# A fused four-layer transformer kernel: order of the work in the slot rounds, and where the third feed-forward's gates are spread

## The reference, cut to the change

Four layers of attention and feed-forward follow one another on x (2 x 512 tokens of 128 channels, held as two chunks of 512). The change acts in the feed-forward of layer 2 and the slot attention of layer 3.

## Time and profile before

| | us |
|---|---|
| median of 3 runs | 501.39 (500.81 to 502.49) |
| the profiled execution: its own time | 504.31 |
| its span | 502.5 |
| TensorE busy / VectorE / ScalarE / GpSimd | 441.7 / 325.0 / 229.9 / 133.1 |
| share of the chain that ended last: PE / DVE / ACT | 58% / 22% / 7% |

### The profile page before, as it was taken

How to read it: one execution, slowest core, us unless ns; L and a number is a source line. 1 busy time by engine, 2 the same in 40 slices (tenths; PEclk the granted TensorE clock), 3 DMA queues, 4 the chain that set the end, 5 groups by cost and what they waited for, 6 DMA issues and landing times.

```text
span 502.5 us, 6071 instructions
## 1 busy us (share of the span) xinstructions
PE 441.7 (88%) x1944; PEld 272.9 (54%) x1944; DVE 325.0 (65%) x700; ACT 229.9 (46%) x391; POOL 133.1 (26%) x135
## 2 busy tenths in 40 slices
PE   5779988999997898899998959899569999889996
PEld 2447874655653575565665546578323333356663
DVE  1887625899988775876256274355235685678775
ACT  4045525667591444545411344333047576454442
POOL 0398900168778710017000015034200000000000
PEclk9999999999998899999598899799899999999998
DMA  8812100000002510000000801200100000000000
GB/s 300 326 48 65 47 3 0 0 2 1 0 0 68 195 33 0 2 0 0 1 0 4 307 5 50 64 18 18 50 0 1 0 0 1 1 1 0 1 21 22
DMA packets 10864, 20.82 MB, mean 41 GB/s; under 512 B 1460, under 2 KB 9143, under 8 KB 10306
## 3 DMA queue, kind: packets, MB, share of 16 engines
q1 hardware_dynamic: 10130, 19.38, 11.1%
q0 software_dynamic: 704, 1.06, 0.7%
HBM read 18.86 MB, written 2.91 MB: 43 GB/s over the span
## 4 chain that ended last, share of the span: by engine, by line
PE 58%; DVE 22%; ACT 7%; issue 6%; POOL 4%; DMA 2%; DVEq 0%; POOLq 0%; SPq 0%; PEldq 0%; ACTq 0%
PE ps L730 7%; PE ps L734 6%; PE ps L731 5%; PE ps L661 4%; PE ps L581 3%; PE ps L586 3%; PE ps L1074 2%; PE ps L1155 2%; PE ps L901 2%; PE ps L902 2%; PE ps L922 2%; POOL xT L525 2%; PE ps L797 2%; PE ps L571 2%; PE ps L743 1%
## 5 line engine op out<-in xcount | busy, mean ns | idle before, releaser
L730 PE MATMUL ps<-xnh,wh 128*128 128x512 f32 x112 | 49.9, 445 | 8.0 <-DVE arena L1810 6.7
L571 PE MATMUL ps<-w_base 128*128 128x512 bf16 x191 | 45.4, 379 | 0.0
L734 PE MATMUL ps<-xnl,wh 128*128 128x512 f32 x112 | 44.4, 396 | 0.0
L731 PE MATMUL ps<-xnh,wl 128*128 128x512 f32 x112 | 44.2, 395 | 0.0
L1316 ACT ACTIVATE hidh<-arena 128x512 fp32r<-128x512 f32 x40 | 25.2, 630 | 36.9 <-DVE arena L1819 30.7
L516 POOL TENSOR_TENSOR hidl<-arena,hidh 128x512 fp32r<-128x512 f32 x16 | 22.2, 1385 | 48.4 <-ACT hidh L1377 47.5
L661 PE MATMUL ps<-context,arena 128*128 128x144 f32 (+2 forms) x240 | 32.1, 285 | 0.3 <-DVE arena L1568 0.3
L730 PEld LDWEIGHTS ps<-xnh,wh 128*128 128x128 f32 x112 | 21.3, 190 | 19.5 <-issue 14.3
L571 PEld LDWEIGHTS ps<-w_base 128*128 128x128 bf16 x191 | 18.0, 98 | 24.5 <-issue 7.7
L661 PEld LDWEIGHTS ps<-context,arena 128*128 128x128 f32 (+1 forms) x240 | 29.9, 189 | 1.9 <-ACT arena L1244 1.3
L493 POOL TENSOR_TENSOR wl<-stage,wh 128x384 fp32r<-128x384 f32 x28 | 30.1, 1077 | 2.2
(11 more groups left out here) (305 smaller groups left out, 999.3 us busy)
## 6 DMA issues: line engine op xcount, KB each, us to landing
stage<-in_units SPq DMA_DIRECT2D x35, 192.0 KB, 4.3
arena<-in_w SPq DMA_DIRECT2D x1, 2464.0 KB, 9.0
w_heads<-in_heads SPq DMA_DIRECT2D x1, 1676.0 KB, 8.5
w_heads<-in_w SPq DMA_DIRECT2D x1, 1344.0 KB, 6.2
w_heads<-in_dft SPq DMA_DIRECT2D x1, 1280.0 KB, 5.9
sorted_x<-in_slots SPq DMA_DIRECT2D x1, 910.0 KB, 10.6
arena<-sorted_x SPq DMA_DIRECT2D x1, 585.0 KB, 4.5
w_a<-in_a SPq DMA_DIRECT2D x1, 580.0 KB, 9.0
```

Source lines behind the costliest of these rows:

```text
L571: mm(bank(b), idle_rows[:, 0:P], idle_rows[:, 4 * P:8 * P], start=True, stop=True)
L730: mm(o, unit_part(wh, u, n), hi, start=start, stop=False)
L731: mm(o, unit_part(wl, u, n), hi, start=False, stop=False)
L734: return mm(o, unit_part(wh, u, n), lo, start=False, stop=stop)
```

```diff
@@ -46,7 +46,7 @@
 TOP_DELAYS = 6
 GRU_ITERS = 3
 
-VALUES = [(0, 0), (0, 1), (1, 0), (0, 2), (1, 1), (1, 2)]
+VALUES = [(0, 0), (0, 2), (1, 0), (0, 1), (1, 2), (1, 1)]
 ARENA, CONTEXT = 10800, 4580
 
 ORDER = [(0, 1)] * 5 + [(1, 0)] + [(0, 1)] * 2
@@ -820,8 +820,12 @@
                         center(FFN_LN[i], second)
                     if i in (1, 3) and n == ENDS[i][second][0] - 1:
                         turn_gates(i, second)
+                    if i == 2 and n == 1:
+                        ranks()
                     if i == 2 and n == 2:
-                        ranks()
+                        keep_busy(14, 6)
+                    if i == 2 and n == 5:
+                        shared_gates()
                     if late and n == 2:
                         keep_busy(10, 5)
                     if n < N:
@@ -840,6 +844,9 @@
                         gates_out(n - 1)
                     if n >= 2:
                         down(n - 2)
+                    if i == 2 and n == 3:
+                        for c in range(B):
+                            turn_gates(i, c)
 
                     if i == 1 and n == ENDS[i][0][1] + 5:
                         center(FFN_LN[i] + 1, 0)
@@ -855,6 +862,7 @@
             def ranks():
 
                 need("sort")
+                keep_busy(3, 6)
                 pe.wait_ge(S["chosen"], 1)
                 pe.wait_ge(S["xrow"], 1)
                 below, every = (w("sort", n).bitcast(BF16) for n in ("below", "every"))
@@ -867,8 +875,6 @@
 
             def shared_gates():
 
-                for c in range(B):
-                    turn_gates(2, c)
                 for c in range(B):
                     pe.wait_ge(F["gT"], B * 2 + c + 1)
                     mm(bank(4 + c), selector("one8", E2, 2 * 8), gateT[0:2 * 8, c, :], start=True, stop=True).then_inc(F["bc"], 1)
@@ -923,6 +929,7 @@
                                  start=(k == 0), stop=(k == len(I2_TILES) - 1))
                     ins.then_inc(F["d"], 1)
 
+                keep_busy(6, 5)
                 turn_x(0)
                 for j in range(N + 2):
                     if j < N:
@@ -934,7 +941,7 @@
                     if 1 <= j < N + 1:
                         turn_h(j - 1)
                 for c in range(B):
-                    keep_busy(12 if c == 0 else 0, 3)
+                    keep_busy(26 if c == 0 else 0, 3)
                     pe.wait_ge(y_loaded[c], 16)
                     for q, t in enumerate(tiles_of(c)):
                         ins = tr(ps[:, 4 + c, q * P:(q + 1) * P], y_tok[:, t, :], ident)
@@ -1110,6 +1117,7 @@
                 s = A3
                 center(6, 0)
                 center(6, 1)
+                keep_busy(6, 3)
                 mean(6, 0)
 
                 def state(k):
@@ -1195,7 +1203,6 @@
                 logits(2, c)
             rows()
             ffn(2, late=False)
-            shared_gates()
             experts2()
             slots()
             ffn(3, late=True)
@@ -1314,26 +1321,32 @@
 
                             act.wait_ge(s["d"], z["d"] + m - 2)
                         nc.scalar.activation(hidh[:, m % 3, :], hid[:, m % 3, :], ACT.Copy).then_inc(s["hh"], 1)
+                    if i == 2 and n in (3, 5):
+                        shared_gates((n - 3) // 2)
                     if i == 1 and n == ENDS[i][0][1] + 5:
 
                         squares(FFN_LN[i] + 1, 0)
 
             def routed_rows():
 
-                act.wait_ge(S["rows"], 1)
-                nc.scalar.activation(xrow[:, :, 0:P], ps[:, 4:6, :].rearrange("p a (t c) -> p (a t) c", c=P), ACT.Copy).then_inc(S["xrow"], 1)
                 act.wait_ge(F["exp_in"], B * 3)
                 lg = logit[:, :, 0:E2]
                 nc.scalar.activation(lg, lg, ACT.Exp, scale=-1.0).then_inc(F["exp"], B)
+                act.wait_ge(S["rows"], 1)
+                nc.scalar.activation(xrow[:, :, 0:P], ps[:, 4:6, :].rearrange("p a (t c) -> p (a t) c", c=P), ACT.Copy).then_inc(S["xrow"], 1)
+
+            def shared_gates(part):
+
+                for c in range(B):
+                    if part == 0:
+                        act.wait_ge(F["gtp"], B * 2 + c + 1)
+                        nc.scalar.activation(gateT[0:2 * 8, c, :], bank(4 + c, rows=2 * 8), ACT.Copy).then_inc(F["gT"], 1)
+                    else:
+                        act.wait_ge(F["bc"], F_BASE[2]["bc"] + c + 1)
+                        nc.scalar.activation(su[:, c, :], bank(4 + c), ACT.Copy).then_inc(S["gbc"], 1)
 
             def experts2():
                 s, z, N = S, SLOT_BASE, SLOT_TILES
-                for c in range(B):
-                    act.wait_ge(F["gtp"], B * 2 + c + 1)
-                    nc.scalar.activation(gateT[0:2 * 8, c, :], bank(4 + c, rows=2 * 8), ACT.Copy).then_inc(F["gT"], 1)
-                for c in range(B):
-                    act.wait_ge(F["bc"], F_BASE[2]["bc"] + c + 1)
-                    nc.scalar.activation(su[:, c, :], bank(4 + c), ACT.Copy).then_inc(s["gbc"], 1)
 
                 def turned_x(j):
 
@@ -1434,6 +1447,10 @@
                 squares(6, 1)
                 deviation(6, 0)
 
+                def squared(k):
+                    act.wait_ge(s["slot"], k - 1)
+                    nc.scalar.activation(sq[:, k % B, :], slot[:, k % B, :], ACT.Square).then_inc(s["sq"], 1)
+
                 def root(k):
                     act.wait_ge(s["raw"], k + 1)
                     own(nc.scalar.activation(rstd[0:S2, k % B, :], bank(4 * (k % B) + 1, rows=S2), ACT.Ln, bias=RMS_EPS))
@@ -1471,6 +1488,9 @@
                     nc.scalar.activation(gs[:, k % B, :], gt[:, k % B, :], ACT.Tanh, bias=w("a3", "bih", 2, 3)).then_inc(s["n"], 1)
 
                 for k in range(0, HALVES, B):
+                    if k > 0:
+                        for c in range(B):
+                            squared(k + c)
                     root(k)
                     if k == 0:
                         deviation(6, 1)
@@ -1480,12 +1500,11 @@
                     for c in range(B):
                         sum_inverse(k + c)
                     nc.scalar.preload_act_table_set(SILU_SET)
-                    reset(k)
-                    update(k)
-                    reset(k + 1)
-                    candidate(k)
-                    update(k + 1)
-                    candidate(k + 1)
+                    for c in range(B):
+                        reset(k + c)
+                    for c in range(B):
+                        candidate(k + c)
+                        update(k + c)
                     nc.scalar.preload_act_table_set(EXP_SET)
 
                 squares(7, 0)
@@ -1826,7 +1845,7 @@
             def sort():
 
                 E = E2
-                lg, p = logit[:, :, 0:E], routed[2][:, :, 0:E]
+                lg = logit[:, :, 0:E]
                 key = taken[:, :, 0:E]
 
                 def per_token(ap):
@@ -1843,13 +1862,13 @@
                 v_.tensor_copy(xrow[:, :, P + 1].bitcast(U32), w("sort", "token").bitcast(U32)).then_inc(S["pos"], 1)
                 dve.wait_ge(F["exp"], B * 3)
                 own(v_.tensor_scalar(lg, lg, 1.0, None, ALU.add))
-                own(v_.reciprocal(p, lg))
-                own(v_.tensor_reduce(lmax[:, :], p, AX.X, ALU.max))
-                own(v_.tensor_tensor(key, p, per_token(lmax), ALU.is_equal))
+                own(v_.tensor_reduce(lmax[:, :], lg, AX.X, ALU.min))
+                own(v_.tensor_tensor(key, lg, per_token(lmax), ALU.is_equal))
                 own(v_.tensor_tensor(key, key, per_tile(w("sort", "rank")), ALU.mult))
                 own(v_.tensor_reduce(lsum[:, :], key, AX.X, ALU.max))
                 v_.tensor_tensor(chosen[:, 0:NT, :], key, per_token(lsum), ALU.is_equal).then_inc(S["chosen"], 1)
 
+                own(v_.reciprocal(lmax[:, :], lmax[:, :]))
                 own(v_.tensor_scalar(lmax[:, :], lmax[:, :], 1e-8, float(np.float32(1.0 - 1e-8)), ALU.max, ALU.min))
                 own(v_.tensor_scalar(lsum[:, :], lmax[:, :], 0.5, 1e-8, ALU.add, ALU.add))
                 own(v_.tensor_scalar(lsum[:, :], lsum[:, :], 0.5, 2.0, ALU.max, ALU.min))
@@ -2055,13 +2074,8 @@
 
                 def squares(k):
 
-                    c = k % B
-                    if k < B:
-                        dve.wait_ge(xn_ready, nth(6, c))
-                    else:
-                        dve.wait_ge(s["slot"], k - 1)
-                    h = (xn if k < B else slot)[:, c, :]
-                    v_.tensor_tensor(sq[:, c, :], h, h, ALU.mult).then_inc(s["sq"], 1)
+                    dve.wait_ge(xn_ready, nth(6, k))
+                    v_.tensor_tensor(sq[:, k, :], xn[:, k, :], xn[:, k, :], ALU.mult).then_inc(s["sq"], 1)
 
                 def scores(k):
                     c = k % B
@@ -2096,18 +2110,13 @@
                     dve.wait_ge(s["in"], len(VALUES) * (k // B) + VALUES.index((c, 2)) + 1)
                     v_.tensor_tensor(gt[:, c, :], bank(4 * c + 1), gt[:, c, :], ALU.add).then_inc(s["t"], 1)
 
-                def mix(k):
-
```

(20 more changed lines are left out.)

## The result

| | before | after |
|---|---|---|
| median, all runs | 501.46 us (10 runs) | 497.5 us (10 runs, 494.43 to 503.18) |
| ratio, with its 95% interval | | 0.9891 (0.9852 to 0.993) |
| profiled execution: time / span | 504.31 / 502.5 us | 494.43 / 492.5 us |
| mean granted TensorE clock of that execution | 0.958 | 0.974 |

The account below looks back on a forecast made before the run. The prediction put TensorE on the chain where the change acts, but waiting there for VectorE, gates and a DMA. Its terms, 3.0 + 2.0 + 1.0 + 3.25 = 9.25 us, took 501.4 to 492.2 us, between 488.5 and 496.5.

Parts of the forecast that it names:

- Slot rounds: Slot attention: candidate product of chunk 0 moved earlier saves 1.2 us a round, twice, and 0.85 us ending the third: 3.25 us.
- Gates and sort: Third feed-forward: sort 1.3 us earlier, transposes and spreads into slack, first tile then waits for row loads: 3.0 us gained.
- First tiles at full clock: Tile loop's start: four pairs of products, at half clock before (1.54 us a pair), gain 2.0 us with the clock up.
- Reading back: Behind the DMA, which stays: 14 more idle products keep the clock up; transposes and next norm's product gain 1.0 us.
- The way to a slower end: Idle products hold TensorE, ScalarE's squares wait for its table load, scatter DMAs start no earlier: 503.5 us; slower 0.03.

## Why the prediction was right in direction and too large in size

The forecast was 9.25 us less (501.4 to 492.2 us), summed from four terms. The runs gave a ratio of 0.9891 (0.9852 to 0.993), about 5.5 us. The terms (us), from the profiles of the kernel before, of the changed kernel twice, of the new order with none of the 43 added idle products, and of the changed kernel without three of its five groups of them (3 ahead of the ranks, 6 ahead of the loop's first transpose, 6 ahead of the slot norm's mean). "The norm" is the one ahead of the third feed-forward, "the loop" the one over the 14 sorted tiles:

| stretch | before | forecast | changed, two profiles | new order, none added | without three groups |
|---|---|---|---|---|---|
| norm's first product to the loop's first transpose | 32.30 | -3.0 | -1.15, -1.17 | -2.65 | -3.55 |
| from there to the routed result read back | 45.73 | -2.0 | -1.89, -1.71 | -0.51 | +0.07 |
| read back to the first slot scores | 8.03 | -1.0 | +1.32, +1.17 | +0.14 | -1.09 |
| first scores to the first block of value products | 13.91 | 0 | +1.45, 0.00 | +1.70 | +1.63 |
| rest of the slot rounds | 47.80 | -3.25 | -2.77, -2.77 | -2.78 | -2.78 |
| sum | 147.77 | -9.25 | -3.04, -4.48 | -4.10 | -5.72 |

The code of the fourth stretch is unchanged; products in it ran at half clock in three of these four profiles (at 367.39, for one). By the stretches the change is worth 3.0 to 4.5 us, by the executions 5.5 us, and no single term came out as forecast but the second and, within 0.5 us, the last. That the time came within 4 us of the forecast is in part luck.

**Main cause.** The new order makes the gain by removing waits: 2.8 us in the slot rounds, and 2.9 to 3.2 us from the norm to the read-back (the first two rows), where the loop no longer waits for the gates. The added idle products change how those 3 us are split, not their sum: 3.04 and 2.88 with them, 3.16 without. With all the added idle products taken out the kernel kept a ratio of 0.987 (0.982 to 0.992), no worse than the whole change at 0.989. With the slot order alone it was 0.995 (0.992 to 0.998), with the feed-forward's order alone 0.992 (0.988 to 0.995).

**Slot rounds: right mechanism, 0.5 us too much.** The prediction had VectorE start on the candidate earlier, then TensorE hold the second chunk's scores. Measured: 18.47 us a round instead of 19.45, 8.09 instead of 8.89 us at the end, in every kernel with that order. The first chunk's candidate sum comes 2.75 instead of 3.71 us behind the start of the six value products. In the second round the second chunk's slot is ready at 404.84, 9.36 us behind that start, as the prediction had it (9.3 us), but its scores start at 405.84, 10.36 us behind and not 10.1, held by the first chunk's mean square and the gate product behind it. The mean square starts at 404.06 because ScalarE's square waits for a table load that ends at 403.37; the prediction named that wait only as a way to a slower end. The prediction allowed 1.2 us a round; 0.98 came. Whether squares left on VectorE would be better was not tried, and no run separates the new order of the products from the update with one step less.

**Gates and sort: the step that failed.** The prediction moved the first transpose from 32.3 to 29.3 us behind the norm's first product, where the loads arrive, and in that term it put the holding of TensorE by the new idle products at nothing. The loads did arrive: with the feed-forward's order alone the transpose was at +29.12, with the whole order and no added idle product at +29.65, and both times it waited for them. In the changed kernel it is at +31.15. Two groups of idle products hold TensorE there: three ahead of the ranks, the counting products of the sort, and six ahead of the transpose itself. The ranks began 1.95 us behind VectorE's choice in the changed kernel and 1.15 us without added idle products, so 0.8 us is theirs, and the rest is step 0, which now stands ahead of the ranks and ran at half clock in these profiles (without the three groups, and with step 0 at full clock, the ranks began 0.10 us behind the choice). The six took up to 1.46 us. So the idle products took back 1.5 to 2.0 us of the 3.0.

The way to the loads was not as forecast either. VectorE's choice came 1.7 us earlier than before (9.91 against 11.59 us behind the norm's first product, at its start), but the ranks began no earlier (12.08 against 11.91) and the scatter only 0.15 us (15.59 against 15.74). The loads were still issued 1.17 us earlier (26.96 against 28.13), and earlier than in the order without added idle products (27.74), whose scatter began at 14.92. So the 1.3 us forecast for the sort is nearly met at the loads, but not by an earlier scatter; what shortened the scatter itself stays open. The forecast's own numbers do not quite meet: 312.05 plus 2 less 1.3 is 312.75 us and not 313.1, which would have made the term 3.5 us.

**First tiles at full clock: right.** 2.0 us were forecast, 1.9 and 1.7 came, and the first pair of products took 0.85 us instead of 1.54. Without the six idle products ahead of it the pair ran at half clock again (1.53 and 1.54 us in two kernels). Keeping the clock up there bought little beyond what the holding cost: the pair started at +32.98 us with the idle products, at +32.44 without any, and at +31.34 in the kernel without the three groups, whose step 0 ran at full clock.

**Reading back: wrong sign.** 1.0 us of gain was forecast, 1.3 and 1.2 us of loss came. With 14 more idle products TensorE was idle for 1.77 us at the DMA and not 3.76, and the eight transposes behind it ran at full clock (1.44 us, before 1.97). But the norm's four products that followed ran at half clock, 3.47 and 3.54 us for what took 2.61 us before and 1.98 us at full clock. Then six more idle products, from 357.01 on, held the mean product until 358.56, when its input had been there since 356.63. Here the clock fell when the wait was already over. That the 14 idle products did anything is not shown: in the new order with the old 12 ahead of a wait of 3.88 us the picture was the same (1.43, then 3.68 us), while in the old order with 26 the norm's four took 1.98 us, and so they did without the three groups. The Trainium skill, "TensorE: Matmul & The Clock Gate", section "HAM oscillation — how this bites in real kernels", tells of waits for a DMA behind which TensorE starts again at half clock. This trace agrees in part: products behind the wait pay (3.47 us for four), but the transposes right behind it did not.

**The way to a slower end.** The prediction's worst case was that the idle products hold TensorE, the squares wait for the table load and the scatter starts no earlier, and the time rises to 503.5 us. All three happened in part: the first was worth 1.5 to 2.0 us at the sort and 1.5 us (357.01 to 358.56) at the read-back, the second about 0.25 us a round against the forecast, and the scatter began only 0.15 us earlier. The removed waits outweighed them. The prediction counted 40 added idle products; they are 43.

**What the profiles alone would have said wrongly.** The spans of the two profiles differ by 10.0 us. Of these 6.6 us lie in unchanged code ahead of the change. The same changed kernel reached its first changed stage at 277.31 us in one profile and at 282.24 us in another.

**Left open.** The idle products alone, in the old order, gave a ratio of 0.992 (0.989 to 0.996) with a mean granted clock of 0.972 against 0.953. Their profile shows only 0.8 us less in the stretch where they stand; where the other 3 us come from was not settled. Nor is this the only such gap: the new order without added idle products is 4.1 us shorter in its stretch and 6.6 us by its ratio of 0.987. Each kernel's stretches are read from one profile, and the changed kernel's two differ by 1.4 us in theirs.

## What to carry to other kernels

Put idle products where the profile shows that the engine waits for longer than they take, and not directly ahead of an instruction whose input may be there already: here three of five groups together seem to have cost more than they returned. Without them the kernel took 494.95 us (ratio 0.973 to 0.986), with them 498.31 us (0.983 to 0.994); the intervals touch, and in the stretches the difference is 1.2 to 2.7 us, about 1 us of it from a step ahead of them that happened to run at full clock. Compare stages, counted from a common instruction, not spans: unchanged code moved by 6.6 us between two profiles. When a small reduction or a gate stands between two stages, moving it into the steps ahead can be worth as much as shortening a loop: together with an earlier sort it brought the loop's first products 2.5 us forward here, and the shorter slot rounds gave 2.8 us.

## What the runs showed of the hardware

- In the shared steps of the changed kernel a product of 512 columns starts 0.43 us behind the last at half clock (1.2 GHz; five steps from 285.66 to 287.80) and 0.23 us behind it at full clock (2.4 GHz; from 294.36 to 298.01). The Trainium skill, "TensorE: Matmul & The Clock Gate", section "Wait — 56ns, not 53.3ns?", gives 426.7 and 215.7 ns for bf16. The half-clock figure agrees; at full clock the bf16 idle products agree too (in the old order fourteen took 3.18 us and six 1.47 us, 0.21 us for each one more), and the shared steps are a little slower.
- The half-clock stretches do not stand at the same place from run to run. In the same code ahead of the change, the granted clock of eight profiles was 0.95 to 0.98, and the code took 277.31 to 283.92 us. The same page of the Trainium skill, section "What's actually happening", says that the monitor runs free of the kernel's start and that one kernel measures differently by its phase. The two profiles of one kernel (277.31 us at a clock of 0.98, 282.24 us at 0.96) fit that; no run here tests it.
- Half clock can come behind a wait that ended: in the changed kernel the eight transposes behind the DMA took 1.44 us at a granted clock of 1.00, and the four products after them 3.47 us at 0.55. With the new order and 12 idle products ahead of the wait instead of 26 it was 1.43 us at 1.00 and 3.68 us at 0.51.
